# The order of a DMA queue, and transposes for attention A's values, in a fused kernel of two attentions

### What is the reference?

```python
# attention A: 8 heads, low-rank queries and keys with a shared rotary part
c_q, c_kv = xn @ W_DQ + b_DQ, xn @ W_DKV + b_DKV
q = concat([heads(c_q @ W_UQ + b_UQ), heads(c_q @ W_QR + b_QR)])
k = concat([heads(c_kv @ W_UK + b_UK), broadcast(xn @ W_KR + b_KR)])
v = heads(c_kv @ W_UV + b_UV)
a_out = (softmax(q @ k.T * scale_a) @ v) @ W_O + b_O
# attention B: 16 heads of 16; tokens whose mean cosine to a guide, scaled to 0..1
# over the whole input, is above 0.9 form one set, the others a second one
qkv = xn @ W_qkv
x_pos, x_neg = masked_attn(pos), masked_attn(~pos)
reg = (x_pos[:, :5] + x_neg[:, :5]) * 0.5
tok = where(pos, x_pos, x_neg)[:, 5:]
b_out = concat([reg, tok]) @ W_proj + b_proj
out = x + a_out + b_out
```

### What does the change do?

In batch 0's stage A SyncE's queue gets an order of its own (`first_a`): a group's shift goes ahead of the denominators and of the loads of B's keys and queries where they meet, some loads move between other entries, and `load_z` moves from stage B to the end of stage A; GpSimd clears Z and scales, and VectorE inverts, at other steps there. In every stage B the last denominators of A go behind the residual's load, in the last group the store of the first half and the second residual go to the front, and `qk3` is stored behind the reciprocals. Job `va` uses `transpose` on the 32 rows that it needs, in place of a matmul of 96 rows with columns of the identity.

```diff
--- before.py
+++ after.py
@@ -692,59 +692,73 @@
                 src = pick_d[0, 0, :].unsqueeze(0).unsqueeze(1).to_broadcast([64 - B_MAX_ROWS, 2 * QB_, S])
                 sp.dma_start(KB[rows].bitcast(F32), src).then_inc(ones_in, 16)
 
-        def a_steps(n, b, before):
+        def next_shift(n, b, g):
+            kind, nxt = ("a", g + 1) if g + 1 < GA else ("b", 0)
+            shift(n, kind, nxt, a_spot(n, b, ("fa", kind, nxt)))
+
+        def first_a():
+
+            leave_extremes()
+            next_shift(0, None, 0)
+            store_fill(0, None, "qk0")
+            leave_mask()
+            load_b(0, 0)
+            store_fill(0, None, "qk1")
+            next_shift(0, None, 1)
+            load_b(0, 1)
+            dens(0, "a", 0)
+            store_fill(0, None, "qk2")
+            next_shift(0, None, 2)
+            recs(0, "a", 0)
+            load_b(0, 2)
+            dens(0, "a", 1)
+            store_fill(0, None, "qk3")
+            load_b(0, 3)
+            wait_apart(sp, ones_in, 32)
+            next_shift(0, None, 3)
+            recs(0, "a", 1)
+            dens(0, "a", 2)
+            load_z(0)
+            recs(0, "a", 2)
+
+        def a_steps(n, b):
             for g in range(GA):
                 if g:
                     dens(n, "a", g - 1)
-                elif before:
+                else:
                     dens(b, "b", GB - 1)
-                kind, nxt = ("a", g + 1) if g + 1 < GA else ("b", 0)
-                if not before and g == 0:
-                    leave_extremes()
-                if not before and g == GA - 1:
-                    wait_apart(sp, ones_in, 32)
-                shift(n, kind, nxt, a_spot(n, b, ("fa", kind, nxt)))
-                if before:
-                    if g == 0:
-                        freed(b, 3)
-                        load_b(n, 3)
-                        load_z(n)
-                    if g == 2:
-                        store_out(b, 1, [a_spot(n, b, ("po", c)) for c in range(4, NC)])
-                elif g == 0:
-                    store_fill(0, None, "qk0")
-                    leave_mask()
-                    load_b(0, 0)
-                    store_fill(0, None, "qk1")
-                    load_b(0, 1)
+                next_shift(n, b, g)
+                if g == 0:
+                    freed(b, 3)
+                    load_b(n, 3)
+                    load_z(n)
+                if g == 2:
+                    store_out(b, 1, [a_spot(n, b, ("po", c)) for c in range(4, NC)])
                 if g:
                     recs(n, "a", g - 1)
-                elif before:
+                else:
                     recs(b, "b", GB - 1)
-                if not before and g in (1, 2):
-                    store_fill(0, None, f"qk{g + 1}")
-                    load_b(0, g + 1)
 
         def b_steps(b, last):
             n = b + 1
             for g in range(GB):
                 if g:
                     dens(b, "b", g - 1)
-                else:
-                    dens(b, "a", GA - 1)
                 if g + 1 < GB:
                     shift(b, "b", g + 1, b_spot(b, last, ("fa", "b", g + 1)))
                 elif not last:
                     shift(n, "a", 0, b_spot(b, last, ("fa", "a", 0)))
                 if g == 0:
-                    if b == 0:
-                        load_z(b)
                     if not last:
                         first = [b_spot(b, last, j) for j in (sum(JOBS_B[0], []))[:2]]
                         for spot in first:
                             wait_apart(sp, m_full[spot.bank], spot.upto())
                         load_xn(n)
                     load_residual(b, 0)
+                    dens(b, "a", GA - 1)
+                if g == 7:
+                    store_out(b, 0, [b_spot(b, last, ("po", c)) for c in range(4)])
+                    load_residual(b, 1)
                 if not last:
                     if g == 2:
                         store_fill(n, b, "kt0")
@@ -755,23 +769,22 @@
                     if g > 4:
                         freed(b, g - 5)
                         load_b(n, g - 5)
-                    if g >= 4:
+                    if 4 <= g < 7:
                         store_fill(n, b, f"qk{g - 4}")
-                if g == 7:
-                    store_out(b, 0, [b_spot(b, last, ("po", c)) for c in range(4)])
-                    load_residual(b, 1)
                 if g:
                     recs(b, "b", g - 1)
                 else:
                     recs(b, "a", GA - 1)
+                if not last and g == 7:
+                    store_fill(n, b, "qk3")
                 if not last and g == 1:
                     store_fill(n, b, "cq")
                     load_c()
 
-        a_steps(0, None, False)
+        first_a()
         for b in range(B - 1):
             b_steps(b, False)
-            a_steps(b + 1, b, True)
+            a_steps(b + 1, b)
         b_steps(B - 1, True)
         for i in range(4):
             wait_apart(sp, tail_out, i + 1)
@@ -887,15 +900,15 @@
                 add(n, i)
                 if before and i == 1:
                     scale(b, "b", GB - 1)
-                if i in (4, 6):
-                    scale(n, "a", i // 2 - 2)
                 if not before and i in (0, 1, 3, 5):
                     do_split(0, None, f"qk{(0, 1, 3, 5).index(i)}")
+                if not before and i == 6:
+                    clear_z(0)
+                if i in ((4, 6) if before else (5, 7)):
+                    scale(n, "a", i // 2 - 2)
 
         def b_steps(b, last):
             n = b + 1
-            if b == 0:
-                clear_z(b)
             residual(b, 0)
             for g in range(GB):
                 if g < 2:
@@ -1173,8 +1186,8 @@
                     lat = prep_spot(("lat", hf)) if b is None else b_spot(b, False, ("lat", hf))
                     pe.wait_ge(m_free[lat.bank], lat.upto())
                 for c in range(NC):
-                    done = mm(m[:, CA * c:CA * c + CA], latT[0:96, c * P:(c + 1) * P], ident[0:96, CA:2 * CA],
-                              start=True, stop=True)
+                    done = nc.tensor.transpose(m[:, CA * c:CA * c + CA], latT[CA:2 * CA, c * P:(c + 1) * P],
+                                               ident[CA:2 * CA, CA:2 * CA])
             elif kind == "vb":
                 for k in range(KD):
                     done = mm(m[:, 0:D], xnT[:, k, j[1] * P:(j[1] + 1) * P], Wqkv[:, k, 2 * D:3 * D],
@@ -1634,11 +1647,13 @@
                     marks()
                 for j in (j for part in slots[k] for j in part):
                     job(j, a_spot(n, b, j), b if j[0] == "po" else n, b)
-                if k % NC == NC - 1:
-                    if k >= NC:
-                        invert(n, "a", k // NC - 1)
-                    elif before:
-                        invert(b, "b", GB - 1)
+                if k == STEPS_A - 1:
+                    invert(n, "a", GA - 2)
+                elif not before:
+                    if k in (19, 27):
+                        invert(n, "a", k // NC - 2)
+                elif k % NC == NC - 1:
+                    invert(*((n, "a", k // NC - 1) if k >= NC else (b, "b", GB - 1)))
 
         def b_steps(b, last):
             n = b + 1
```

### What does the profiler show before the change?

The page is one execution under the profiler, slowest core; times in us unless marked ns, Lnnn a source line. Parts: engine busy times, 40 slices in busy tenths (PEclk is TensorE's granted clock), DMA queues, the critical chain, the costliest instruction groups (busy, mean ns, idle before and its releaser), DMA issues.

```text
span 2918.4 us, 45402 instructions
## 1 busy us (share of the span) xinstructions
PE 2788.8 (96%) x16881; PEld 1254.4 (43%) x16881; DVE 2268.3 (78%) x4167; ACT 1649.1 (57%) x1898; POOL 1374.5 (47%) x641
## 2 busy tenths in 40 slices
PE   6798899999999999999999999999999999999998
PEld 4653333443344443454334543444434544345433
DVE  5776787777877888778877788778887788777893
ACT  2344465555655556545665556555565456655675
POOL 6657422593216922197224942169221971249401
PEclk9999999999999999999999999999999999999999
DMA  5524225400344014521245013440145112550001
GB/s 174 181 52 91 69 75 115 92 18 32 97 102 84 18 46 117 118 36 39 61 113 109 21 32 97 102 84 20 43 122 114 36 39 61 112 109 21 18 15 38
DMA packets 128776, 213.17 MB, mean 73 GB/s; under 512 B 47648, under 2 KB 76320, under 8 KB 128380
## 3 DMA queue, kind: packets, MB, share of 16 engines
q1 hardware_dynamic: 124748, 202.93, 29.5%
q10 hardware_dynamic: 3808, 7.34, 0.7%
HBM read 138.04 MB, written 72.48 MB: 72 GB/s over the span
## 4 chain that ended last, share of the span: by engine, by line
PE 70%; DVE 12%; POOL 7%; DMA 5%; issue 3%; ACT 2%; SPq 1%; ACTq 0%; POOLq 0%; DVEq 0%
PE O L1253 20%; PE M L1140 12%; DVE mx L1488 9%; PE M L1134 8%; PE S L1238 7%; PE S L1241 6%; PE M L1168 4%; POOL PT L851 3%; POOL PTx L851 2%; PE M L1218 2%; PE M L1220 2%; PE M L1186 2%; DMA qk_d<-stg 2%; PE M L1180 2%; ACT PT L1004 1%
## 5 line engine op out<-in xcount | busy, mean ns | idle before, releaser
L1488 DVE TENSOR_REDUCE mx<-M 128x1 f32<-128x512 f32 x3072 | 1951.3, 682 | 378.6 <-PE M L1134 194.6
L1004 ACT ACTIVATE PT<-S 128x1024 f32<-128x1024 f32 x1280 | 1240.2, 1022 | 746.7 <-PE S L1241 472.6
L1140 PE MATMUL M<-KB,QB 50*128 50x512 f32 x2048 | 618.9, 477 | 29.8 <-DVE mx L1488 12.4
L1253 PE MATMUL O<-PT,VB 128*32 128x512 f32 x4096 | 547.5, 607 | 1.7 <-ACT PT L1004 1.7
L1140 PEld LDWEIGHTS M<-KB,QB 50*128 50x128 f32 x2048 | 253.2, 184 | 638.4 <-DVE mx L1488 323.8
L1134 PE MATMUL M<-KA,QA 98*128 98x512 f32 x1024 | 418.7, 458 | 17.6 <-DVE mx L1488 16.5
L1241 PE MATMUL S<-QB,KB 52*128 52x512 f32 x2048 | 376.7, 432 | 11.4 <-ACT PT L1004 7.9
L1004 ACT ACTIVATE PTx<-S 128x1024 f32<-128x1024 f32 x256 | 248.4, 1022 | 207.3 <-PE S L1238 152.8
L1238 PE MATMUL S<-QA,KA 114*128 114x512 f32 x1024 | 319.0, 413 | 13.8 <-ACT PTx L1004 6.3
L1134 PEld LDWEIGHTS M<-KA,QA 98*128 98x128 f32 x1024 | 173.6, 190 | 301.5 <-issue 241.8
L851 POOL TENSOR_TENSOR PT<-PT,PTx 128x2048 f32<-128x2048 f32 x64 | 292.3, 4573 | 21.3 <-POOL PT L851 9.9
(11 more groups left out here) (169 smaller groups left out, 2105.3 us busy)
## 6 DMA issues: line engine op xcount, KB each, us to landing
qk_d<-stg SPq DMA_DIRECT2D x32, 1024.0 KB
KA<-kt_d SPq DMA_DIRECT2D x48, 512.0 KB, 7.3
QB<-qk_d SPq DMA_DIRECT2D x192, 128.0 KB
KB<-qk_d SPq DMA_DIRECT2D x192, 128.0 KB
kt_d<-stg SPq DMA_DIRECT2D x16, 1024.0 KB
RB<-recb_d SPq DMA_DIRECT2D x63, 256.0 KB
PT<-in_x SPq DMA_DIRECT2D x8, 1024.0 KB, 7.5
RB<-rec_d SPq DMA_DIRECT2D x32, 256.0 KB
```

The source lines that it names most:

```text
L1004: nc.scalar.activation(probs(kind, of_a)[:, 2 * pair:2 * pair + 2, :], Sg[pair][:, :].rearrange("p (j s) -> p j s", j=2), ACT.Exp, scale=S ...
L1140: done = mm(m[:, :], QB[rows, 2 * q + a, at:at + P], KB[rows, 2 * q + a, keys], start=True, stop=True)
L1253: last = mm(O[32 * jj:32 * jj + 32, :], lhs, probs(kind, k)[:, jj, :], start=(c == 0), stop=(c == NC - 1), skip_group_check=True)
L1488: v.tensor_reduce(mx[:, g % 2, unit, kh:kh + 1], m[:, :], AX.X, ALU.max).then_inc(free, 1)
```

### What were the times without the change?

| what | before |
|---|---|
| time, median of 3 runs (lowest to highest) | 2926.73 us (2919.12 to 2929.86) |
| the profiled execution: its time, its span | 2920.25 us, 2918.4 us |
| TensorE matmuls (PE) busy | 2788.8 us, 96% |
| VectorE (DVE) busy | 2268.3 us, 78% |
| ScalarE (ACT) busy | 1649.1 us, 57% |
| GpSimd (POOL) busy | 1374.5 us, 47% |
| mean granted TensorE clock, of full speed | 0.988 |
| chain that ended last: PE, DVE, POOL, DMA | 70%, 12%, 7%, 5% |
| matmuls of job `va` (line 1176, 96x32), all batches | 128 records, 15.7 us busy |
| transposes of job `rt` (line 1199, 128x128), all batches | 64 records, 10.5 us busy |

### What was predicted before the run?

TensorE was taken to bound the kernel, its matmuls busy for 96% of the span. Stops 14.7 + clock 5 + va 5 - new waits 3 = 21.7 us, so 2926.7 - 21.7 = 2905 us, between 2893 and 2921 us 8 times in 10.

### Faster or slower?

Change in run time: -1.2%.

The changed kernel takes 2890.43 us (median of 4 runs, 2887.29 to 2895.43), the kernel before 2928.3 us beside it: a ratio of 0.9876, 95% interval [0.9856, 0.9896], or about 36 us less (30 to 42). The profiled execution has a span of 2885.4 us, against 2918.4 us, and a mean granted clock of 0.992, against 0.988.

What follows compares the result with a forecast made beforehand.

Steps and rivals of the forecast that it cites:

- Va: Job va, busy 15.7 us in 128 records: transposes appear once each, so at most half, 7.9 us, is saved; 5 us taken.
- The clock: Three stretches holding TensorE's stops, granted clock 0.88 to 0.89: 9.6 us against full clock, of which 5 us counted as regained.
- The three stops: Batch 0's stage A and start of stage B: TensorE's waits for QA 6.2, QB 3.2, Z 5.3 us go, 14.7 us.
- The 3 us for new waits: First stage A: two shifts now stand behind stores of qk, so 3 us is taken off the gain.
- I count nothing: Stage B's moves in later batches mostly change GpSimd's waits, and TensorE hardly waits for GpSimd there: no gain counted.
- The way to a slower kernel: Shifts behind qk stores cost 14 us, qk3's later store delaying Z's clearing and GpSimd's sums 21 us: 2940 us.

### Why the prediction had the direction right and the size wrong

The change was put at 2905 us, 2893 to 2921 us, and takes 2890.43 us, below that range: 36 us less (30 to 42), where 21.7 us were forecast. The main cause of the measured outcome, and of the miss, is the transposes: job va as a transpose, alone in the kernel before, takes 19 us off (13 to 25). The rest is TensorE's three stops in batch 0's stage A and at the beginning of its stage B, with the lower clock behind them, less one new stop, and perhaps some microseconds at the starts of the later stages A, which the runs can't tell from nothing.

- **Va, put at 5 us and at most 7.9 us, is where the sum failed.** The step was "half the records, so at most half of 15.7 us". The job's busy time fell to 5.4 us, since a transpose's record is not only single but shorter (222 against 276 ns); one job takes 0.68 us in place of 1.97 us, 8 x 1.29 = 10.3 us in all. The larger error was to count only the job. With the matmul of 96 rows the granted clock fell to half, 1.2 GHz, right behind the job in 13 of the 28 stages B in four profiled executions (0.66 to 0.83 over the 10 us there, 1.7 to 3.4 us lost each); with transposes it stayed full in all 21 of three executions (1.00). Over all runs the time lost to the clock, (1 - mean granted clock) x span, went from 41 to 29 us by the transposes alone; the drops right behind the job cost 2 to 12 us in an execution, so they are a part of these 12 us, and where the rest lies is open. The Trainium skill ("Perfetto Trace Analysis", "Transposes") says to use a transpose rather than a standard matmul where one is meant; the trace agrees, with 0.68 against 1.97 us. A matmul on the same 32 rows, without the transpose, made the kernel 11 us slower than before (6 to 16), so it isn't the rows.
- **The clock, put at 5 us, gave back about 18 us:** 41 us lost before, 23 us after, and the transposes alone account for 12 us of it. Only the three stretches with stops were counted. The drops behind va could hardly be seen in the profile of the kernel before, which had one where two other executions with the matmul kept had five each; its clock, 0.988, was above the median of 20 executions, 0.986. That the drops at the stops follow the stops holds: with Z's stop gone by stage B's order alone, the clock of 330 to 360 us went from 0.89 to 1.00, and in an execution in which the wait for QB was 0.6 us in place of 3.2 us, with the old order, that of 300 to 330 us did the same.
- **The three stops, put at 14.7 us, went:** what is left of these waits is 0.3 us. Their size is not fixed: two other executions with the old order in that stage had 11.2 and 12.4 us, since the wait for QB differs. The order of the first stage alone took 11 us off (6 to 16). But Z's stop had two cures. Besides the earlier load of Z, the move of A's last denominators behind the residual's load takes it away by itself: stage B's order alone took 14 us off (9 to 18), and with that one move undone only 3.5 us (7.3 us less to 0.6 us more). The three parts, 19 + 11 + 14 us, exceed the whole by 7.9 us, and the trace shows one gain of 7.7 us that two of them share: 44.2 - 7.7 = 36.5 us, against 36.3 us. That they agree so closely is luck, as each part is known to some 5 us.
- **The 3 us for new waits had the wrong cause and too small a size.** The wait was expected from shifts behind stores of qk, and these cost nothing that TensorE shows. The new wait is VectorE's: it stood 5.8 us before a reciprocal whose denominators left the queue late, TensorE stopped for 5.5 us, and the clock of the 30 us around it was 0.83, which is 5.1 us. With that reciprocal moved into stage B, the stop and most of the drop went, and that place was reached 6.5 us earlier; the whole kernel's time did not become measurably shorter (2889.14 us).
- **"I count nothing" for stage B's moves in the later batches, since TensorE hardly waits for GpSimd there, was nearly right, and its reason doubtful.** TensorE names hardly any wait for GpSimd at the starts of the stages A, yet at the end of batch 6, where GpSimd's first sum began 4.0 us earlier, TensorE was 4.0 us earlier, through ScalarE, whose waits for those sums fell from 10.7 to 2.7 us. Over the seven starts the profile after is 8.1 us ahead, but single executions differ there by several microseconds without this change; the runs with that group's order alone allow 7.3 us to nothing.
- **The way to a slower kernel**, shifts and Z's clearing behind stores of qk (35 us in all), did not come about: GpSimd did wait 13.2 us for qk3's store, but it had waited 16.3 us for the residual before.

### What carries over to other kernels?

Where a row of short matmuls only transposes data, a transpose can be worth more than its own time, here 19 us for a job that became 10 us shorter: count the job, and then look at the granted clock right behind it, in more than one execution, since one profile may happen to have few of the drops. In an in-order DMA queue ask of each late transfer what stands ahead of it and who waits there; two moves may cure the same stop, and their gains must not be added. An engine that waits for a transfer in the midst of work others need passes the wait on: placing that instruction is part of placing the transfer.

### What did the runs show of the hardware that was not expected?

- A float32 matmul of 32 rows and 32 columns has records hardly shorter than one of 96 rows (median 271 against 276 ns, weight loads 187 against 192 ns), and the clock lost 59 us with it against 41 us with 96 rows; a transpose of the same 32 rows has half as many records of 222 ns, weight loads of 137 ns, and 29 us lost. Why fewer rows lower the clock was not tried.
- The time of one and the same kernel goes with the clock of the execution: of 20 runs of the kernel before, 2919 to 2935 us, the fastest had a mean clock of 0.991 and the slowest 0.982, or 26 us against 53 us lost, though the times differ by 16 us only.
- A drop of the clock behind a short matmul job does not come each time: the same 96-row job had it in 1, 5, 5 and 2 of the seven stages B of four executions.
